# Queries and keys of an attention layer in three matrix products of 128 features instead of four of 96

## The edit

Queries and keys, 384 features together, are formed in three chunks of 128: chunk 0 is queries alone, chunk 2 keys alone, and chunk 1 holds 64 features of each. The features are laid out anew on the host (`turned`). `keys` forms chunks 2 and 1, `queries` forms chunk 0, so that five matmuls fewer are issued in each group. ScalarE takes the features to their places in three copies for the queries and six for the keys, in place of two and four. The tokens get a tile of their own, `xn_c`, without gaps, and GpSimd writes all three places of `xn_t` from it. Orders change: ScalarE copies the first pair's turned probabilities ahead of the third pair's exponentials, and does four of the six copies of keys after the second pair's probabilities; VectorE adds the attention of the group before ahead of the first pair's sums; GpSimd normalises the third pair ahead of the splitting of expert weights.

```diff
@@ -143,7 +143,8 @@
         eps_sb = sb("eps_sb", [TT, TILES])
         xn = [sb(f"xn{i}", [TT, TILES, DIM]) for i in range(2)]
         xn_room = sb("xn_room", [128, 3 * GI * TK + 128 - TK], F16)
-        xn_t = xn_room[:, 0:3 * GI * TK].rearrange("p (s i a k) -> p s i a k", s=3, a=TRI, k=TOK)
+        xn_t = xn_room[:, 0:3 * GI * TK].rearrange("p (i a k) -> p i a k", a=TRI, k=TOK)
+        xn_c = sb("xn_c", [128, 3, GT], F16)
         q_t = sb("q_t", [HD, 2, QW])
         k_x = sb("k_x", [HD, 2, GI, 2, TOK])
         v_bd = sb("v_bd", [TK, GI, TRIPLES, ODD])
@@ -282,6 +283,11 @@
         FEATURES = ((0, slice(0, 128)), (DIM - 128, slice(256 - DIM, 128)))
         LOW_ROWS = (slice(0, 128), slice(0, DIM - 128))
 
+        TWO, ONE, ALL = slice(0, 64), slice(64, HD), slice(0, HD)
+        Q_PIECES = ((TWO, 1, 0, 0, GT), (ALL, 0, 1, 0, 0), (ONE, 1, 1, HD, 0))
+        K_PIECES = ((ALL, 0, 0, 0, 0), (ONE, 1, 0, HD, 0), (TWO, 1, 0, 64, GT))
+        K_FIRST, K_REST = K_PIECES[:1], K_PIECES[1:]
+
         TURN2_BANK = [2] * (NG - 2) + [1, 0]
 
         def places(eng, regs, first):
@@ -378,9 +384,8 @@
 
                 pool.wait_ge(xt_high[0], n + 1)
                 pool.wait_ge(xt_low[0], 2 * n + 2)
-                pool.tensor_copy(xn_t[:, :, :, 1:TRI, :].rearrange("p s i a k -> p (s i) a k"),
-                                 xn_t[:, :, :, 0:1, :].rearrange("p s i a k -> p (s i) a k")
-                                 .broadcast_to([128, 3 * GI, TRI - 1, TOK])).then_inc(xt_spread, 1)
+                pool.tensor_copy(xn_t, xn_c[:].rearrange("p s (i k) -> p (s i) k", k=TOK).unsqueeze(2)
+                                 .broadcast_to([128, 3 * GI, TRI, TOK])).then_inc(xt_spread, 1)
 
             def group(g):
                 normalise(g, 0)
@@ -391,12 +396,12 @@
                     inverse_std(g - 1, 1)
                 if g + 1 < NG:
                     spread_tokens(g + 1)
-                if 1 <= g <= W_GROUPS:
-                    split_low(g - 1)
                 if pairs_of(g) > 2:
                     normalise(g, 2)
                 if g + 2 < NG:
                     inverse_std(g + 2, 0)
+                if 1 <= g <= W_GROUPS:
+                    split_low(g - 1)
 
             pool.memset(v_bd[:], 0.0).then_inc(zeroed, 1)
             pool.wait_ge(zeroed, ZEROED)
@@ -449,25 +454,26 @@
             def copy_high(n):
 
                 act.wait_ge(xn_turned[0], n + 1)
-                act.activation(xn_t[:, 0:3:2, :, 0, :],
-                               work_ps[1][:, 0:2 * GT].rearrange("p (c i k) -> p c i k", c=2, k=TOK), ACT.Copy)\
+                act.activation(xn_c[:, 0:3:2, :], work_ps[1][:, 0:2 * GT].rearrange("p (c t) -> p c t", c=2), ACT.Copy)\
                     .then_inc(xt_high[0], 1)
 
             def copy_q(n):
 
                 act.wait_ge(q_done, n + 1)
-                for c in range(2):
-                    act.activation(q_t[:, c, 0:GT], work_ps[1][0:HD, c * GT:(c + 1) * GT], ACT.Identity,
-                                   bias=q_bias_sb[:, c:c + 1], scale=1.0 / SPLIT).then_inc(q_copied, 1)
-
-            def copy_k(n):
+                for to, c, bank, at_row, col in Q_PIECES:
+                    rows = slice(at_row, at_row + to.stop - to.start)
+                    act.activation(q_t[to, c, 0:GT], work_ps[bank][rows, col:col + GT], ACT.Identity,
+                                   bias=q_bias_sb[to, c:c + 1], scale=1.0 / SPLIT).then_inc(q_copied, 1)
+
+            def copy_k(n, pieces):
 
                 act.wait_ge(k_done, n + 1)
-                for c in range(2):
-                    src = work_ps[0][0:HD, c * GT:(c + 1) * GT].rearrange("p (i k) -> p i k", k=TOK)
+                for to, c, bank, at_row, col in pieces:
+                    rows = slice(at_row, at_row + to.stop - to.start)
+                    src = work_ps[bank][rows, col:col + GT].rearrange("p (i k) -> p i k", k=TOK)
                     for b in range(2):
-                        act.activation(k_x[:, c, :, b, :], src, ACT.Identity, bias=k_bias_sb[:, c, b:b + 1],
-                                       scale=k_sel_sb[:, b:b + 1]).then_inc(k_copied, 1)
+                        act.activation(k_x[to, c, :, b, :], src, ACT.Identity, bias=k_bias_sb[to, c, b:b + 1],
+                                       scale=k_sel_sb[to, b:b + 1]).then_inc(k_copied, 1)
 
             def exps(g, p):
                 act.wait_ge(shift_done, nth(g, p) + 1)
@@ -519,15 +525,16 @@
                     scale_weights(g - 1)
                 if g + 1 < NG:
                     copy_high(g + 1)
+                copy_prob(g, 0)
                 if pairs_of(g) > 2:
                     exps(g, 2)
-                copy_prob(g, 0)
                 if 1 <= g <= W_GROUPS:
                     split_high(g - 1)
                 if g + 1 < NG:
-                    copy_k(g + 1)
+                    copy_k(g + 1, K_FIRST)
                 copy_prob(g, 1)
                 if g + 1 < NG:
+                    copy_k(g + 1, K_REST)
                     copy_q(g + 1)
 
             for kc in range(2):
@@ -536,7 +543,7 @@
             copy_high(0)
             act.wait_ge(attn_loaded, 16 * ATTN_LOADS)
             act.wait_ge(zeroed, ZEROED)
-            copy_k(0)
+            copy_k(0, K_PIECES)
             copy_q(0)
             for g in range(NG):
                 group(g)
@@ -624,22 +631,22 @@
                                           xn[w][:, t, f0:f0 + 128], ident32_sb[0:TT, 0:TT])
                 mm.then_inc(xn_turned[w], 1)
 
-            def query_key(bank, first_col, done):
-                for c in range(2):
-                    for i, (wh, kc, slot) in enumerate(PARTS):
-                        mm = pe.matmul(work_ps[bank][:, c * GT:(c + 1) * GT],
-                                       qkv_hl[:, wh, kc, first_col + c * HD:first_col + c * HD + 128],
-                                       xn_t[:, slot, :, 0, :], start=(i == 0), stop=(i == len(PARTS) - 1))
-                mm.then_inc(done, 1)
+            def query_key(bank, col, chunk):
+                for i, (wh, kc, slot) in enumerate(PARTS):
+                    mm = pe.matmul(work_ps[bank][:, col:col + GT],
+                                   qkv_hl[:, wh, kc, chunk * 128:(chunk + 1) * 128],
+                                   xn_c[:, slot, :], start=(i == 0), stop=(i == len(PARTS) - 1))
+                return mm
 
             def keys(n):
                 pe.wait_ge(xt_low[0], n * 2 + 2)
                 pe.wait_ge(xt_high[0], n + 1)
-                query_key(0, DIM, k_done)
+                query_key(0, 0, 2)
+                query_key(0, GT, 1).then_inc(k_done, 1)
 
             def queries(n):
 
-                query_key(1, 0, q_done)
+                query_key(1, 0, 0).then_inc(q_done, 1)
 
             def values(g, j):
 
@@ -654,8 +661,8 @@
                 mm.then_inc(v_done, 1)
 
             def scores(g):
-                pe.wait_ge(q_copied, 2 * g + 2)
-                pe.wait_ge(k_copied, 4 * g + 4)
+                pe.wait_ge(q_copied, 3 * g + 3)
+                pe.wait_ge(k_copied, 6 * g + 6)
                 if g > 0:
                     pe.wait_ge(shift_done, nth(g, 0))
                 pairs = pairs_of(g)
@@ -750,7 +757,7 @@
                     if g + 2 < NG:
                         pe.wait_ge(h_ready, g + 3)
                     elif g + 1 < NG:
-                        pe.wait_ge(q_copied, 2 * g + 4)
+                        pe.wait_ge(q_copied, 3 * g + 6)
                     else:
                         pe.wait_ge(v_copied, nth(g, 1) + 1)
                     turn(g - 1, 1, TURN2_BANK[g - 1])
@@ -918,9 +925,8 @@
             def low_halves(n):
                 dve.wait_ge(xt_high[0], n + 1)
                 for c, (_, rows) in enumerate(FEATURES):
-                    dve.tensor_tensor(xn_t[LOW_ROWS[c], 1 + c, :, 0, :],
-                                      work_ps[1][rows, c * GT:(c + 1) * GT].rearrange("p (i k) -> p i k", k=TOK),
-                                      xn_t[rows, 2 * c, :, 0, :], ALU.subtract).then_inc(xt_low[0], 1)
+                    dve.tensor_tensor(xn_c[LOW_ROWS[c], 1 + c, :], work_ps[1][rows, c * GT:(c + 1) * GT],
+                                      xn_c[rows, 2 * c, :], ALU.subtract).then_inc(xt_low[0], 1)
 
             def token_sums(n):
 
@@ -982,9 +988,10 @@
                 shift(g, 1)
                 copy_v(g, 1)
                 norm(g + 1, 0)
+                if g > 0:
+                    add_attention(g - 1)
                 sums(g, 0)
                 if g > 0:
-                    add_attention(g - 1)
                     moments(g - 1, 1)
                 copy_v(g, 2)
                 sums(g, 1)
@@ -1173,7 +1180,8 @@
     part = np.arange(HD)
     group, half, lane = part // 32, part % 32 // HDIM, part % HDIM
     spread = np.concatenate([(4 * group + 2 * c + half) * HDIM + lane for c in range(2)])
-    turned = np.concatenate([spread, DIM + spread, 2 * DIM + np.arange(DIM)])
```

(2 more changed lines are left out.)

## What the kernel has to compute

```python
w1 = w_in + LORA_SCALE * (B_in @ A_in)
c = jnp.einsum('ble,eo->blo', x, w1) + b_in
q, k, v = jnp.split(c, 3, axis=2)
...
w = jnp.einsum('bhqd,bhkd->bhqk', q, k)
band = jnp.tril(jnp.ones((L, L), jnp.float32))
w = w * band + NEG * (1.0 - band)
w = jax.nn.softmax(w, axis=-1)
a = jnp.einsum('bhqk,bhkd->bhqd', w, v)
```

## The kernel as it stood

| what | us |
|---|---|
| median of 3 runs (lowest to highest) | 336.16 (335.82 to 336.53) |
| the profiled execution: its time | 336.25 |
| the profiled execution: its span | 334.3 |
| PE busy in the span | 297.0 (89%) |
| DVE busy | 219.2 (66%) |
| ACT busy | 142.4 (43%) |
| POOL busy | 99.6 (30%) |

### Profiler output for the unedited kernel

How to read it: one execution, slowest core, us unless ns; L and a number is a source line. 1 busy time by engine, 2 the same in 40 slices (tenths; PEclk the granted TensorE clock), 3 DMA queues, 4 the chain that set the end, 5 groups by cost and what they waited for, 6 DMA issues and landing times.

```text
span 334.3 us, 8913 instructions
## 1 busy us (share of the span) xinstructions
PE 297.0 (89%) x3145; PEld 233.2 (70%) x3146; DVE 219.2 (66%) x569; ACT 142.4 (43%) x342; POOL 99.6 (30%) x165
## 2 busy tenths in 40 slices
PE   8998998989989899999898758887999999999675
PEld 3686787878878787878787657543666666666564
DVE  0448487887969595969696947567855555554254
ACT  1132435454454555453636233135544444443331
POOL 0316418171625344453627142205000000000231
PEclk9999999999999999999999979999999999999855
DMA  6893202020201111020000000000000000000034
GB/s 208 286 421 129 82 3 84 3 84 2 82 5 39 45 12 73 2 85 1 2 2 2 2 1 2 2 0 0 3 0 3 2 0 0 0 0 0 19 86 116
DMA packets 7346, 15.76 MB, mean 47 GB/s; under 512 B 2122, under 2 KB 5132, under 8 KB 7056
## 3 DMA queue, kind: packets, MB, share of 16 engines
q1 hardware_dynamic: 6346, 15.00, 13.4%
q10 hardware_dynamic: 966, 0.28, 0.4%
HBM read 13.46 MB, written 1.82 MB: 46 GB/s over the span
## 4 chain that ended last, share of the span: by engine, by line
PE 51%; DVE 23%; issue 11%; ACT 7%; DMA 3%; POOL 2%; ACTq 1%; POOLq 1%; DVEq 0%
PE turn_ps L839 7%; PE score_ps L825 6%; PE work_ps L825 6%; PE att_ps L699 6%; PE att_ps L839 5%; PE work_ps L630 4%; ACT k_x L469 4%; DVE row_max L953 4%; DVE v_bd L943 3%; DVE row_sum L965 3%; PE score_ps L672 3%; DMA causal_sb<-in_causal 3%; PE work_ps L651 3%; DVE xn L915 2%; PE score_ps L603 2%
## 5 line engine op out<-in xcount | busy, mean ns | idle before, releaser
L367 POOL TENSOR_TENSOR prob<-prob,inv_sum 128x444 f32<-128x444 f32 x32 | 29.7, 931 | 78.5 <-DVE inv_sum L970 78.5
L474 ACT ACTIVATE prob<-prob 128x444 f32<-128x444 f32 x32 | 18.4, 574 | 75.8 <-DVE prob L958 75.8
L614 PE MATMUL work_ps<-early 128*111 128x192 f32 x264 | 47.3, 329 | 3.0 <-DVE h L896 3.0
L614 PEld LDWEIGHTS work_ps<-early 128*111 128x111 f32 x264 | 41.9, 176 | 5.2 <-DVE h L896 4.6
L699 PE MATMUL att_ps<-prob_t,v_bd 111*64 111x37 f32 x512 | 21.6, 232 | 14.2 <-ACT prob_t L482 14.1
L436 POOL TENSOR_TENSOR prob<-staged,one 128x74 f32<-128x74 f32 x21 | 6.1, 310 | 92.4 <-DVE staged L1137 81.8
L1125 DVE CAST early<-hid 128x333 f32 (+1 forms) x54 | 18.1, 335 | 23.4 <-ACT hid L567 23.2
L699 PEld LDWEIGHTS att_ps<-prob_t,v_bd 111*64 111x64 f32 x512 | 17.9, 140 | 21.2 <-ACT prob_t L482 20.4
L839 PE MATMUL turn_ps<-early,w2a_hl 128*128 128x333 f16 x162 | 31.9, 306 | 0.7 <-ACT staged L573 0.7
L1127 DVE TENSOR_TENSOR early<-hid,early 128x333 f32 (+1 forms) x54 | 27.4, 507 | 7.5 <-DVE early L1125 2.1
L651 PE MATMUL work_ps<-qkv_hl,xn_room 128*128 128x192 f16 x320 | 30.0, 246 | 0.2 <-DVE v_bd L943 0.2
(11 more groups left out here) (130 smaller groups left out, 553.8 us busy)
## 6 DMA issues: line engine op xcount, KB each, us to landing
early<-in_x SPq DMA_DIRECT2D x10, 666.0 KB, 4.1
staged<-in_w SPq DMA_DIRECT2D x1, 2304.0 KB, 9.2
staged<-in_w SPq DMA_DIRECT2D x1, 1728.0 KB, 14.0
out<-h SPq DMA_DIRECT2D x10, 144.0 KB
early<-in_x SPq DMA_DIRECT2D x2, 333.0 KB, 6.7
early<-in_tok_w SPq DMA_DIRECT2D x2, 288.0 KB, 4.2
early<-in_w_in SPq DMA_DIRECT2D x1, 576.0 KB
out<-h SPq DMA_DIRECT2D x10, 22.5 KB
```

The source lines that it names most:

```text
L367: pool.tensor_tensor(pr, pr, inv_sum[i % 2][:].unsqueeze(2).broadcast_to([128, HEADS, TOK]), ALU.mult).then_inc(prob_ready, 1)
L614: mm = pe.matmul(work_ps[2][0:TT, t * DIM:(t + 1) * DIM], x_sb[n % 2][:, k, t * TT:(t + 1) * TT], tok_w_sb[:, k, :], start=(k == 0), stop= ...
```

## Measured

The kernel now needs 4.8% more time.

The changed kernel takes 352.56 us (median of 4 runs, 351.31 to 354.30) against 336.35 us before: 1.0483 times as long, with a 95% interval of 1.0433 to 1.0534. The profiled execution took 351.31 us, its span is 349.6 us, 15.3 us more than the span before.

What follows compares the result with a forecast made beforehand. ScalarE's copies of queries and keys were to bound each group: 143.07 + 2.78 + 1.29 = 147.14 us against 147.38, some 0.2 us less in each of ten hand-overs, about 2 us in all, giving 334.0 us (331.0 to 337.2).

Steps and rivals of the forecast that it cites:

- The new orders close two gaps, and the keys are done 0.7 us sooner: TensorE's gaps before the embedding (0.37 us) and first weighing (0.32 us) should close, the keys finishing about 0.7 us sooner.
- Five matmuls fewer save 0.58 us: On TensorE, five of a group's ten matmuls of queries go, half of 1.15 us, 0.58 us.
- The copies become the limit, and their chain is 1.29 us longer: Scores wait for ScalarE's copies; three more add 1.29 us, ending at 147.14 us against 147.38, some 0.2 us less per hand-over.
- TensorE could reach the next scores well over a microsecond sooner, but waits for the copies: TensorE could be ready for each group's scores over a microsecond sooner, but they wait for every copy of queries and keys.
- The strongest way to a slower kernel: copies that start no sooner, 0.44 us in each of ten groups, 340.6 us: ScalarE or keys held up elsewhere: copies end at 147.82 us, 0.44 us late per group; slower by over 0.2%: chance 0.18.
- GpSimd's longer copy falls where VectorE has slack: GpSimd's longer copy of tokens was said to fall where VectorE has slack; no size was given.

## Review

### Why the prediction was wrong

The prediction was 334.0 us (331.0 to 337.2); the kernel took 352.56 us. The main cause: ScalarE's three additional copies for queries and keys make TensorE wait about 1.6 us before every group's scores, and in six groups the granted clock of TensorE then fell from 1.00 to 0.50 (from 2.4 to 1.2 GHz) for several microseconds. Those six groups took 18.80 to 20.27 us in place of 17.68, 13.9 us together, where the whole span grew by 15.3 us. With that wait partly filled by three matmuls of zeros the kernel took 338.34 us, 14.2 us less, and nothing else was changed but the order of two waits. The Trainium skill, "TensorE: Matmul & The Clock Gate", says in its Part 1, on the HAM clock gate, that "the default state is throttled, and activity releases the throttle"; the trace agrees in the group in which the clock was 0.50 after TensorE had been busy for 0.19 us of 1.70, and one group later the same wait was followed by 1.00.

- *The new orders close two gaps, and the keys are done 0.7 us sooner.* Right, and the gain was larger than forecast: from the start of one group's scores, ScalarE's first copy of keys begins after 13.13 us in place of 14.06, 0.93 us sooner. A third gap, 0.77 us ahead of the second weighing, went unpriced; it shrank to 0.43 us. With the products and copies of before put back, and the orders and the tokens without gaps kept, the kernel took 318.7 us, 5.5% less than before, and a group 15.87 us. These were the good part of the change, and the additional copies hid it.
- *Five matmuls fewer save 0.58 us.* Nearly: the queries take 0.64 us in place of 1.15. But none of it reaches the end, as the scores wait for ScalarE and not for TensorE.
- *The copies become the limit, and their chain is 1.29 us longer.* Right as a mechanism, and undersized: from the first copy of keys to the end of the last of queries it is 4.50 us (132.91 to 137.41), against 2.78 before and the 4.07 forecast. Four copies of 32 and 64 rows took 1.95 us in a row. This and the larger head start nearly cancel: a group at the full clock takes 17.68 us, against 17.69 before and about 17.5 forecast. So far the forecast would have been off by some 2 us, the saving that it hoped for.
- *TensorE could reach the next scores well over a microsecond sooner, but waits for the copies.* This is the step that failed. The wait was seen and taken as free, slack that costs nothing beyond the moment at which it ends. It was the expensive part: behind a wait of 1.60 us the clock fell in six groups, which cost 13.9 us. The kernel before never had such a wait in its regular groups (TensorE's longest regular wait was 0.77 us), and its clock was 1.00 from 45 to 185 us; its one wait of 3.62 us, near the end, was followed by 0.50 too.
- *The strongest way to a slower kernel: copies that start no sooner, 0.44 us in each of ten groups, 340.6 us.* The wrong one. The copies did start sooner; the loss came with the lower clock behind TensorE's waits.
- *GpSimd's longer copy falls where VectorE has slack.* Right: two normalisations on VectorE beside it took 2.22 us in place of 1.67, and the kernel of 318.7 us has them at 2.22 us as well.

That ScalarE's copies are enough by themselves to slow the kernel is shown by one more: the four products of before, with the new orders and the same nine copies, took 342.99 us, 24.3 us more than with six. They cost twice there: a group took 17.54 us in place of 15.87 even at the full clock, and the clock fell in two of its groups.

### What to carry to other kernels

When a change makes TensorE faster than the engine that it hands over to, work out how long it will then sit idle in each round, and compare that with the longest regular wait of the profile in which the clock is full: a wait that the old kernel did not have may cost more than its own length. A few matmuls of zeros in the wait are a cheap test: if the time falls and the granted clock stays up, the clock was the cause. Fewer, fuller matmuls are no gain if another engine pays for them with more copies on the path: count the instructions of the whole chain up to the next wait, and try the parts of a bundled change one by one, as one may hide the worth of the others.

### What the runs showed of the hardware that was not expected

- The same wait does not always bring the clock down. In the changed kernel TensorE sat idle for 1.95 us ahead of 42.89 us and 1.60 us ahead of 119.78 us with no dip behind it, and 1.60 us ahead of 79.27 us with one. Four executions of it took between 351.31 and 354.30 us. The Trainium skill, "TensorE: Matmul & The Clock Gate", Part 1, says of the window in which TensorE's activity is watched that it is "free-running", which would let the same wait count differently from group to group; no run here shows that window.
- A copy on ScalarE cost nearly the same with fewer rows: in the changed kernel the copies of keys, 222 columns each, took 530 ns on average with 96 rows, 533 with 64 and 524 with 32. Cutting such a copy in two by rows so doubled its price.
- VectorE's normalisation, 0.66 us for two tiles when alone, took 1.67 us beside GpSimd's copy of 1.30 us and 2.22 us beside the one of 1.85 us. Both times it starts within 0.05 us of the copy, and it was longer beside the longer copy; the reason was not tested.
